# A graph layer on one core: dots and weighing of the one-hot rows in two instructions of two tiles each

**Profiler page.** The page is one execution under the profiler, slowest core; times in us unless marked ns, Lnnn a source line. Parts: engine busy times, 40 slices in busy tenths (PEclk is TensorE's granted clock), DMA queues, the critical chain, the costliest instruction groups (busy, mean ns, idle before and its releaser), DMA issues.

```text
span 2121.8 us, 41982 instructions
## 1 busy us (share of the span) xinstructions
PE 2019.6 (95%) x11466; PEld 1603.3 (76%) x11466; DVE 1678.7 (79%) x4639; ACT 342.8 (16%) x636; POOL 1576.0 (74%) x1637
## 2 busy tenths in 40 slices
PE   6899999999999999999999999999999999999998
PEld 5777787887777777777777777777777777777776
DVE  5578877878888788888888888887788888887877
ACT  5211111111111111111111111111111111111111
POOL 6477777777777777777777777777777777777775
PEclk9799988989999899989998999999899999998999
DMA  5232323333333333333333333333333333333332
GB/s 149 74 71 71 74 71 71 72 74 73 72 75 74 72 74 72 74 74 74 72 75 72 73 75 73 73 72 76 71 72 74 74 72 74 73 73 74 73 73 59
DMA packets 160622, 158.30 MB, mean 75 GB/s; under 512 B 87570, under 2 KB 132534, under 8 KB 160602
## 3 DMA queue, kind: packets, MB, share of 16 engines
q0 software_dynamic: 77376, 132.16, 25.9%
q1 hardware_dynamic: 82088, 24.49, 5.2%
q10 hardware_dynamic: 1138, 1.43, 0.2%
HBM read 149.90 MB, written 8.03 MB: 74 GB/s over the span
## 4 chain that ended last, share of the span: by engine, by line
POOL 34%; issue 24%; DMA 14%; PE 13%; DVE 13%; DVEq 1%; POOLq 1%; ACT 0%; ACTq 0%; SPq 0%
POOL y L381 34%; DMA y<-table,idx 14%; DVE hot L686 4%; DVE msg L667 3%; PE ps_w L894 3%; DVE dot L661 3%; PE ps_s L922 3%; PE ps_s L924 2%; PE ps_h L887 2%; DVE dots L656 1%; PE ps_w L855 1%; DVEq L745 0%; PE ps_h L844 0%; DVE acc L742 0%; POOLq L390 0%
## 5 line engine op out<-in xcount | busy, mean ns | idle before, releaser
L381 POOL DMA_INDIRECT y<-table,idx x1612 | 1542.0, 957 | 524.3 <-issue 484.7
L894 PEld LDWEIGHTS ps_w<-w_fc,hr 100*128 100x128 f32 x3224 | 541.6, 198 | 333.4 <-issue 333.4
L894 PE MATMUL ps_w<-w_fc,hr 100*128 100x192 f32 x3224 | 665.7, 352 | 0.0
L922 PE MATMUL ps_s<-hot,msg 128*128 128x128 f32 x3216 | 483.1, 297 | 59.3 <-DVE msg L677 58.6
L922 PEld LDWEIGHTS ps_s<-hot,msg 128*128 128x128 f32 x3216 | 436.7, 207 | 100.7 <-DVE msg L677 98.3
L487 ACT ACTIVATE hr<-ps_h 100x512 f32<-100x512 f32 x403 | 240.7, 597 | 1676.0 <-PE ps_h L887 1676.0
L887 PE MATMUL ps_h<-rad,w_fc 10*100 10x512 f32 x806 | 465.7, 659 | 1.4 <-issue 1.4
L656 DVE TENSOR_TENSOR dots<-y,attr_sb 128x384 f32<-128x384 f32 x404 | 225.2, 557 | 259.5 <-DMA y<-table,idx 259.0
L924 PE MATMUL ps_s<-hot,msg 128*128 128x64 f32 x3216 | 430.1, 280 | 0.0
L924 PEld LDWEIGHTS ps_s<-hot,msg 128*128 128x128 f32 x3216 | 421.4, 204 | 0.0
L742 DVE TENSOR_TENSOR acc<-acc,ps_s 64x32 f32 (+1 forms) x1612 | 325.1, 202 | 72.9 <-PE ps_s L924 32.2
(11 more groups left out here) (83 smaller groups left out, 506.5 us busy)
## 6 DMA issues: line engine op xcount, KB each, us to landing
y<-table,idx POOLq DMA_INDIRECT x1612, 2.6
rad<-in_radial SPq DMA_DIRECT2D x202, 40.0 KB
xres<-in_x SPq DMA_DIRECT2D x7, 560.0 KB, 5.1
out<-xres SPq DMA_DIRECT2D x49, 80.0 KB
table<-y SPq DMA_DIRECT2D x6, 560.0 KB, 3.2
idx<-in_src SPq DMA_DIRECT2D x202, 4.0 KB
attr_sb<-in_attr SPq DMA_DIRECT2D x202, 16.0 KB
dst_i<-in_dst ACTq DMA_DIRECT2D x1, 808.0 KB, 7.2
```

Source lines behind the costliest of these rows:

```text
L381: nc.gpsimd.indirect_dma_start(out=y[:, j, t, :], out_offset=None, in_=table, in_offset=bass.IndirectOffsetOnAxis(ap=idx[:, j // HALF, col ...
L894: ins = nc.tensor.matmul(ps_w[:, s, t, 0:NW], hr[:, s, t * P:(t + 1) * P], w_fc2[:, :], start=True, stop=True)
L922: nc.tensor.matmul(ps_s[:, s, 0:4 * W], msg[:, s, t, 0:P], hot[:, s, t, 1:V, :], start=(t == 0), stop=(t == T - 1))
```

**Starting point.**

| | before |
|---|---|
| median of 3 runs | 2118.2 us (2117.71 to 2125.68) |
| the profiled execution's own time | 2123.53 us |
| its span | 2121.8 us |
| mean granted TensorE clock | 0.93 |
| PE busy | 2019.6 us (95%) |
| VectorE (DVE) busy | 1678.7 us (79%), 4639 instructions |
| GpSimd (POOL) busy | 1576.0 us (74%), 1637 instructions |
| ScalarE (ACT) busy | 342.8 us (16%) |
| chain that ended last | POOL 34%, issue 24%, DMA 14%, PE 13%, DVE 13% |
| first and last gather start | 74.4 us, 2106.1 us |

**Reference program.**

```python
h = jnp.maximum(_layernorm(x), 0.0)
l0, l1 = linear(h)                      # (N, 64), (N, 32, 3)
w0, w1, w2, w3 = split(relu(radial @ W_fc1) @ W_fc2)
y0, y1 = l0[edge_src], l1[edge_src]
e0, e1 = edge_attr[:, :1], edge_attr[:, 1:4]
m0 = w0 * y0 * e0
m1 = (w1 * y0)[:, :, None] * e1[:, None, :]
m2 = (w2 * e0)[:, :, None] * y1
m3 = w3 * jnp.einsum('eud,ed->eu', y1, e1) * INV_SQRT3
s0, s1, s2, s3 = (segment_sum(m, edge_dst) for m in (m0, m1, m2, m3))
out = x + self_linear(h) + 0.5 * last_linear(s0, s1, s2, s3)
```

**Change tried.**

`edge_dots` and `weigh` each issue two instructions of two tiles, where they issued one of four. The semaphore is raised by the second. In the last group `edge_dots` is called with two tiles at a time, so it issues one instruction a call, as before.

```diff
 def edge_dots(j, lo=0, hi=T):
-    nc.vector.tensor_tensor(dots[:, lo:hi, :, :], vectors(j, lo, hi),
-                            attr_of(j, 1, 4, lo, hi).unsqueeze(3).to_broadcast([P, hi - lo, 3, MUL1]),
-                            ALU.mult).then_inc(dots_done, 1)
+    for at, to in ((n, n + T // 2) for n in range(lo, hi, T // 2)):
+        ins = nc.vector.tensor_tensor(dots[:, at:to, :, :], vectors(j, at, to),
+                                      attr_of(j, 1, 4, at, to).unsqueeze(3).to_broadcast([P, to - at, 3, MUL1]), ALU.mult)
+    ins.then_inc(dots_done, 1)
...
 def weigh(g, j, s):
     dve.wait_ge(hot_done, g + 1)
-    nc.vector.tensor_tensor(hot[:, s, :, 1:V, :], hot[:, s, :, 0:1, :].to_broadcast([P, T, 4, W]),
-                            attr_of(j, 0, 4).unsqueeze(3).to_broadcast([P, T, 4, W]), ALU.mult).then_inc(msg_done, 1)
+    for lo, hi in ((0, T // 2), (T // 2, T)):
+        ins = nc.vector.tensor_tensor(hot[:, s, lo:hi, 1:V, :], hot[:, s, lo:hi, 0:1, :].to_broadcast([P, hi - lo, 4, W]),
+                                      attr_of(j, 0, 4, lo, hi).unsqueeze(3).to_broadcast([P, hi - lo, 4, W]), ALU.mult)
+    ins.then_inc(msg_done, 1)
```

**After the run.** Change in run time: +0.3%.

| | before | after |
|---|---|---|
| median | 2120.0 us (42 runs, 2112.38 to 2130.41) | 2126.24 us (42 runs, 2118.52 to 2134.78) |
| ratio | | 1.003, 95% interval 1.002 to 1.0039 |
| the profiled execution's own time | 2123.53 us | 2131.11 us |
| its span | 2121.8 us | 2129.4 us |
| PE busy | 2019.6 us | 2003.3 us |

A forecast was written before the change was run, and what follows sets the result against it. The prediction took GpSimd's row gathers to bound the kernel, with VectorE's added work hidden in idle time except behind the last gathers: 2118.2 + 0.2 = 2118.4 us, range 2113 to 2127 us.

The forecast's parts named there:

- its base: The time before the change from which the sum starts: 2118.2 us, to which 0.2 us was added.
- The range: Whole kernel: 2113 to 2127 us, since the three times of before spread over 8 us.
- the gathers set the pace: Edge stage: GpSimd's 1612 row gathers, four a group, bound it at 1.26 us a gather and 5.03 us a group.
- the change costs VectorE 0.13 us a group: Two more VectorE instructions a group: halved dots add 0.07 us, the halved weighing 0.06 us, together 0.13 us.
- this work as such costs nothing: Edge groups: VectorE's added 0.13 us goes into its idle time and doesn't slow the gathers.
- The step that failed: Each edge group: VectorE's added 0.13 us fits in 0.64 us of idle time, so the gathers keep their pace.
- 0.64 us of idle time: VectorE's wait ahead of its dots in a mean group, 259.5 us in all.
- only 0.2 us at the end: Behind the last gathers, VectorE works without a pause: one whole group and one more weighing add about 0.2 us.
- The rival named: Every group: late VectorE results hold gathers back, adding 52 us, for 2170 us; chance of slower by over 0.5%: 0.05.

**Why the prediction was right in its range and wrong in its sum.**

The prediction gave 2118.4 us, 0.2 us over its base, and a range of 2113 to 2127 us; measured were 2126.24 us against 2120.0 us. The main cause of the measured 0.3% (6.2 us) is that gathers on GpSimd are held at their start by VectorE's weighing (the multiplication of the one-hot rows), whose end the change moved into the start of the next gather. Away from the falls of TensorE's clock (the stretches at its lower level and the 15 us behind each), 174 gathers were held for 13.2 us in the trace after, and 16 for 4.7 us in the trace before. Adding a small reduction of 160 columns ahead of the otherwise unchanged dots, which moves the weighing's end further the same way, made 392 held gathers and a time of 2151.86 us, 1.54% over the kernel before.

- **The range** held, near its upper end, but partly by luck. It was taken from the spread of three times, and no term of the sum in it allowed for a gather that gets longer.
- **That the gathers set the pace** was right. In the trace after, VectorE still idled for 236.6 us ahead of the dots, and what lengthened the gather stage (first gather's start to the last one's) was longer gathers, not a wait for VectorE's results: in all eight traces the stage is 2014.6 to 2014.9 us plus the time by which gathers went over 0.946 us each.
- **That the change costs VectorE 0.13 us a group** was right: its busy time grew by 52.2 us over 403 groups. That this work as such costs nothing was right too: a reduction of 64 columns behind the weighing added 0.21 us of busy time to each group, and the kernel took 2120.8 us against 2118.4 us, ratio 1.0006 with an interval that holds 1.
- **The step that failed** was that the added 0.13 us "fits in the 0.64 us of idle time, and the gathers keep their pace", so that only 0.2 us at the end would show. It took an engine that waits for no result of another to be free of it. The traces show two engines tied without a semaphore: where VectorE is already running an instruction with both inputs in SBUF when a gather starts, the gather's last 0.82 us begin only when that instruction has ended. In the kernel before, the weighing ended 0.03 us behind the nearest gather's start (median), under the 0.13 us from which on a hold begins; in the kernel after it ended 0.16 us behind it. The change's 0.13 us used this margin up. The mean of 957 ns against a usual gather of 946 ns, in the profile before, was the visible sign: 18.4 us of holds were in the kernel already. One stood between the very rows of VectorE from which the prediction took its durations, where the weighing ran from 2099.25 to 2099.93 us:

```profile
2099.60 1.15 POOL L381 DMA_INDIRECT y<-table,idx  x1 [0.30 <-issue]
```

- **It is a threshold, not a sum.** With the weighing alone in halves the kernel took 2113.8 us against 2118.4 us (ratio 0.9974, 0.9954 to 0.9994), with the dots alone in halves 2117.2 us (0.9997, 0.9981 to 1.0013). Either moves the weighing's end by half as much. It stood over 0.153 us behind the nearest gather's start in 13 of 302 and 9 of 306 groups away from the falls, and in 172 of 309 with both. In these two traces the rows also landed 0.05 us earlier than in the one of the change, so part of that distance isn't the halves' own; an estimate without it gives 38 and 29 groups. Halves also cap a hold, at 0.27 us in the trace after where it was 0.52 us before, which made holds near the clock's falls shorter (62 for 6.4 us, against 50 for 13.7 us, with 393 and 476 gathers near falls). The weighing alone in halves kept that gain; in the change the new holds elsewhere used it up.
- **The order alone gives most or all of it back.** With both in halves, but the weighing issued ahead of the wait for the rows, the kernel took 2120.0 us, ratio 1.0005 (0.9988 to 1.0021), with the same instructions on VectorE; the change's interval (1.002 to 1.0039) just touches this one. It wasn't faster than before: 126 gathers were still held, and VectorE was left with 130.5 us of idle time to catch up in.
- **The rival named** was a VectorE that holds the gathers back by late results, 52 us slower. The side was right; neither its mechanism nor its size came true.

What stays open: in the one profiled execution of each, the stage of the gathers grew by 2.7 us, and the medians of 42 runs differ by 6.2 us. The holds away from the falls grew by 8.5 us and those near them shrank by 7.3 us, partly since the execution after had fewer falls. So the sign and the way are shown, and the full 6.2 us aren't accounted for by one pair of traces. How much of them lies behind the last gather, where the prediction had its 0.2 us, wasn't measured: there the trace before shows 15.7 us, the one after 23.5 us, and the other six 12.8 to 19.9 us.

**What to carry to other kernels.**

When GpSimd issues the transfers that set the pace, look at VectorE's instructions with both inputs in SBUF that are already running at the starts of those issues, even where VectorE idles and no semaphore ties the two; the durations of the issues (their median against their mean and longest) tell whether they are held. Split the long one of such instructions to cap the hold, but keep its end from moving past the next issue's start: here 0.07 us more was free and 0.13 us more was not. Leave room in that margin: the landing of the rows alone moved it by 0.05 us from trace to trace. Test such parts one by one, since their effects don't add.

**What the runs showed of the hardware.**

- An indirect gather mostly takes 0.942 to 0.948 us on GpSimd and starts each 1.25 us. When VectorE's `tensor_tensor` with two inputs in SBUF is already running at its start and runs on past 0.128 us behind it, the gather is held, with few exceptions, and ends 0.814 to 0.823 us behind that instruction's end (90% of the holds). In eight traces all held gathers but the first of each, 1067, met such an instruction. Where it began 0.05 us or more ahead of the gather and ran on past 0.153 us behind the gather's start, the gather was held 1020 times out of 1023; where it began less than 0.05 us ahead, 32 times out of 93; where it began with the gather or behind it, never in 1827. The longest gather of each of the five kernels with the weighing whole took 1.46 to 1.49 us.
- A hold ends between two such instructions of VectorE, even back to back ones: in the kernel after the longest, 1.21 us, ended 0.82 us behind the end of the weighing's first half, while the second half ran. With dots and weighing both in halves no hold was over 0.27 us; with the weighing whole they reached 0.54 us.
- A reduction of 64 columns that VectorE ran between did no harm to the gathers where it stood behind the weighing (53 held, 15.0 us, against 66 and 18.4 us), and the kernel was 4.4 us slower in the median where it stood ahead of the dots (ratio 1.0024, 1.0003 to 1.0045).
